# A cross-attention and feed-forward block: transposes by DMA, feed-forward units of 1024 columns, weights rounded on ScalarE

**Profiler page.** How to read it: one execution, slowest core, us unless ns; L and a number is a source line. 1 busy time by engine, 2 the same in 40 slices (tenths; PEclk the granted TensorE clock), 3 DMA queues, 4 the chain that set the end, 5 groups by cost and what they waited for, 6 DMA issues and landing times. The chain is left out here.

```text
span 714.4 us, 15849 instructions
## 1 busy us (share of the span) xinstructions
PE 671.0 (94%) x4848; PEld 377.2 (53%) x4882; DVE 590.4 (83%) x1178; ACT 458.0 (64%) x730; POOL 418.0 (59%) x427
## 2 busy tenths in 40 slices
PE   4889999999999999958999999999999999999996
PEld 3556666665666656534545454545454545454452
DVE  3478888888888888746899999999999999999983
ACT  2366665565666666652768686868686767677663
POOL 3244555444444444123777777777777777777773
PEclk9999999999999999988899999999999999999999
DMA  7234544443443433130000000000000000000000
GB/s 245 79 100 145 162 141 132 132 150 116 134 132 132 132 118 113 50 118 0 16 17 29 15 29 15 29 15 29 19 25 29 15 29 15 29 15 29 16 31 29
DMA packets 45673, 50.14 MB, mean 70 GB/s; under 512 B 3664, under 2 KB 28240, under 8 KB 45392
## 3 DMA queue, kind: packets, MB, share of 16 engines
q1 hardware_dynamic: 44832, 48.25, 21.1%
q10 hardware_dynamic: 816, 1.57, 0.6%
HBM read 41.42 MB, written 8.39 MB: 70 GB/s over the span
## 5 line engine op out<-in xcount | busy, mean ns | idle before, releaser
L326 POOL TENSOR_TENSOR h<-PT,w_in 128x512 f32<-128x512 f32 x128 | 167.1, 1316 | 51.8 <-ACT PT L483 51.6
L488 ACT ACTIVATE h<-h,quant_h 128x1024 f32<-128x1024 f32 x64 | 70.1, 1141 | 104.1 <-DVE quant_h L948 104.1
L297 POOL TENSOR_TENSOR oL<-h,oH 128x512 fp32r<-128x512 f32 x32 | 43.2, 1349 | 157.5 <-ACT oH L381 157.5
L710 PE MATMUL ST<-w_up,v_side 128*128 128x512 bf16 x511 | 132.2, 381 | 0.1
L710 PE MATMUL S<-w_up,v_side 128*128 128x512 bf16 x480 | 125.5, 381 | 5.5 <-DVE PT L923 3.5
L375 ACT ACTIVATE PT<-ST 128x1024 f32<-128x1024 f32 x64 | 65.7, 1027 | 90.8 <-PE ST L576 90.4
L727 PE MATMUL Y<-w_down,hT 128*128 128x512 bf16 x511 | 116.1, 380 | 0.2 <-ACT hT L495 0.2
L932 DVE TENSOR_REDUCE peak_c<-h 128x1 f32<-128x512 f32 x128 | 87.0, 680 | 24.4 <-POOL h L326 24.4
L332 POOL TENSOR_SCALAR w_in<-h 128x1024 bf16<-128x1024 f32 x64 | 66.6, 1047 | 54.2 <-ACT h L488 54.2
L923 DVE SCALAR_TENSOR_TENSOR PT<-S,step_x,b_up 128x512 f32<-128x512 f32 x128 | 95.5, 746 | 2.1 <-PE S L710 0.7
L926 DVE SCALAR_TENSOR_TENSOR w_in<-ST,step_x,b_up 128x512 f32<-128x512 f32 x128 | 95.1, 743 | 1.2 <-PE ST L710 0.5
(11 more groups left out here) (99 smaller groups left out, 1177.6 us busy)
## 6 DMA issues: line engine op xcount, KB each, us to landing
h<-in_x SPq DMA_DIRECT2D x32, 256.0 KB, 2.7
w_in<-in_L_ffn_gate_w SPq DMA_DIRECT2D x32, 256.0 KB, 2.9
w_in<-in_L_ffn_val_w SPq DMA_DIRECT2D x32, 256.0 KB, 3.3
w_in<-in_L_ffn_out_w SPq DMA_DIRECT2D x32, 256.0 KB, 3.7
out<-y_out SPq DMA_DIRECT2D x32, 256.0 KB, 2.0
k_side<-in_ctx SPq DMA_DIRECT2D x32, 64.0 KB, 2.4
v_side<-in_ctx SPq DMA_DIRECT2D x32, 64.0 KB, 2.8
X<-in_L_xattn_Wc ACTq DMA_DIRECT2D x1, 1024.0 KB, 6.4
```

The costliest lines, as they stand in the source:

```text
L326: pool.tensor_tensor(h[t.half][:, c, :], gate[:, c, :], val[:, c, :], ALU.mult).then_inc(h_ready, 1)
L488: act.activation(half_h, half_h, ACT.Identity, bias=ROUND, scale=quant_h[:, t.half:t.half + 1]).then_inc(hr_ready, 1)
L710: last = pe.matmul(B[c % 2], xqT[:, t.half, k * P:(k + 1) * P], w_up[:, part, k, c * 512:(c + 1) * 512], start=(k == 0), stop=(k == KD - 1))
```

**Old kernel.**

| | before |
|---|---|
| time, median of three | 711.33 us |
| the profiled execution: its own time | 716.2 us |
| the profiled execution: span | 714.4 us |
| busy PE / DVE / ACT / POOL | 94% / 83% / 64% / 59% |
| mean granted PE clock | 0.986 |
| 360 to 680 us (feed-forward): PE busy | 317.12 of 320 us |
| the same stretch, DVE / ACT / POOL | 296.18 / 228.97 / 245.94 us |
| 20 to 290 us (attention): PE busy | 259.93 of 270 us |
| one DVE maximum over 128x1024 from PSUM (L774) | 1205 ns |
| one ACT pass over 128x1024 of h (L488) | 1141 ns |
| one ACT silu over 128x512 (L483) | 620 ns |

**Task.**

```python
def bit_linear(x, w, b):
    gamma_x = jnp.clip(jnp.max(jnp.abs(x), axis=-1, keepdims=True), 1e-05, None)
    scale_x = 127.0 / gamma_x
    x_dq = jnp.clip(jnp.round(x * scale_x), -128.0, 127.0) / scale_x
    gamma_w = jnp.clip(jnp.mean(jnp.abs(w)), 1e-05, None)
    w_dq = jnp.clip(jnp.round(w / gamma_w), -1.0, 1.0) * gamma_w
    return jnp.einsum('bsd,hd->bsh', x_dq, w_dq) + b
# x: (32, 128, 512), ctx: (32, 128, 128), 4 groups of 4 heads of 32, hidden 2048
x = x + attention(layernorm(x), ctx, ctx) @ Wc.T + bc
z = layernorm(x)
gate, val = silu(bit_linear(z, gate_w, gate_b)), bit_linear(z, val_w, val_b)
x = x + bit_linear(gate * val, out_w, out_b)
```

**Modification.**

- All transposes of bf16 tiles (the ternary weights, the rounded x, the rounded h) leave PE and ACT and become DMA transposes issued by SP. hT has two buffers, and the down projection of a tile runs one turn later.
- The gate and value units are 1024 columns wide. Gate and value units take turns in three pairs of PSUM banks. DVE's bias step and peak and ACT's silu are 1024 wide; POOL's products stay 512 wide, two for each signal. The down projection alternates between two banks.
- The weights are rounded on ACT instead of DVE. Normalising x for the feed-forward layer moves from DVE to POOL, and the unrounding of the second half of h from POOL to ACT.
- In attention DVE splits the negated maxima into a rounded and a low part (`low_m`) ahead of their transpose, and `in_slot` adds the two.
- All loops are written out.

```diff
-def steps(eng, first, last, step):
-    with eng.Fori(first // 2, last // 2) as turn:
-        for half in range(2):
-            step(Tile(turn, half))
...
+        mh = sb("mh", [P, GROUPS, PER_GROUP], fp32r)
...
+        pairs = (S, ST, TD)
+        Y2 = (Y, O)
...
+            def turn_w(t):
+                chunk = t.n - WCHUNKS
+                sp.wait_ge(tern_ready, chunk + 1)
+                up = w_up[:, :, :, :].rearrange("p m k n -> p (m k) n")
+                sp.dma_start_transpose(up[:, :, chunk * P:(chunk + 1) * P],
+                                       tern[:, 0:2, :].rearrange("p m n -> p (m n)")).then_inc(w_turned, 16)
+                sp.dma_start_transpose(w_down[:, chunk, :].rearrange("p (r n) -> p r n", n=P), tern[:, 2, :]).then_inc(w_turned, 16)
...
+            def turn_x(t):
+                if t.there():
+                    sp.wait_ge(xq_ready, t.n + 1)
+                    wait(sp, up_done, (t.n - 1) * 4)
+                    sp.dma_start_transpose(xqT[:, t.half, :].rearrange("p (k n) -> p k n", n=P), xq[:, t.half, :]).then_inc(x_placed[t.half], 16)
+            def turn_h(t, part):
+                if t.there():
+                    sp.wait_ge(hq_ready[part], t.n + 1)
+                    wait(sp, down_done, t.n - 1)
+                    sp.dma_start_transpose(hT[:, t.half, part * 1024:(part + 1) * 1024].rearrange("p (k n) -> p k n", n=P),
+                                           hq[:, part * 1024:(part + 1) * 1024]).then_inc(h_placed[part], 16)
...
+            def step2(t):
+                store(t.ahead(-2))
+                turn_x(t.ahead(2))
+                turn_h(t, 0)
+                turn_h(t, 1)
+            straight(0, 1, turn_x)
+            straight(-1, 0, step2)
...
+            def ln2(t):
+                if t.there():
+                    u = t.half
+                    pool.wait_ge(rstd2_ready, t.n + 1)
+                    wait(pool, xq_ready, t.n - 1)
+                    pool.tensor_scalar(xr[:, u, :], X[:, t.n, :], minus_mean[:, t.n:t.n + 1], rstd[:, u:u + 1], ALU.add, ALU.mult).then_inc(xn2_ready, 1)
+            def add_bo(t):
+                if t.there():
+                    pool.wait_ge(xn2_ready, t.n + 1)
+                    pool.wait_ge(squared, t.n + 1)
+                    if t.n == 0:
+                        pool.wait_ge(bo_in, 16)
+                    pool.tensor_tensor(X[:, t.n, :], X[:, t.n, :], bo[:], ALU.add).then_inc(bo_added, 1)
+            def gated(t, pair):
+                if t.there():
+                    pool.wait_ge(silu_done, t.n * 2 + pair + 1)
+                    pool.wait_ge(up_read, t.n * 4 + pair * 2 + 2)
+                    wait(pool, hq_ready[0], t.n - 1)
+                    wait(pool, hq_ready[1], t.n - 1)
+                    if t.n == 1 and pair == 0:
+                        pool.wait_ge(wc_done, TILES)
+                    for c in range(2 * pair, 2 * pair + 2):
+                        last = pool.tensor_tensor(h[t.half][:, c, :], gate[:, c, :], val[:, c, :], ALU.mult)
+                    last.then_inc(h_ready, 1)
+            def unround(t):
+                if t.there():
+                    wait(pool, h_placed[0], t.n * 16)
+                    pool.wait_ge(hr_ready, t.n * 2 + 1)
+                    half_h = h[t.half][:, 0:2, :].rearrange("p c n -> p (c n)")
+                    pool.tensor_scalar(hq[:, 0:1024], half_h, -ROUND, 1.0, ALU.add, ALU.mult).then_inc(hq_ready[0], 1)
...
+            def step2(t):
+                unround(t)
+                gated(t.ahead(1), 0)
+                gated(t.ahead(1), 1)
+                root2(t.ahead(4))
+                ln2(t.ahead(4))
+                add_bo(t.ahead(1))
...
+            def round_w(t, part):
+                if part == 0:
+                    act.wait_ge(w_got[t.half], t.turn * 48 + 48)
+                    if t.n == WCHUNKS:
+                        act.wait_ge(gamma_ready, 1)
+                act.activation(w_in[:, t.half, part, :], w_in[:, t.half, part, :], ACT.Identity, bias=ROUND,
+                               scale=inv_gamma[:, part:part + 1]).then_inc(w_rounded, 1)
...
-            def place_w_up(t):
-                chunk = t.n - WCHUNKS - 1
-                act.wait_ge(w_turned, chunk * 2 + 1)
-                up = w_up[:, :, :, :].rearrange("p m k n -> p (m k) n")
-                act.activation(up[:, :, bass.ds(chunk * P, P)], T[:].bitcast(bf16).rearrange("p (m n) -> p m n", n=P),
-                               ACT.Copy).then_inc(w_up_placed, 1)
-            def place_w_down(t):
-                chunk = t.n - WCHUNKS - 1
-                act.wait_ge(w_turned, chunk * 2 + 2)
-                act.activation(w_down[:, bass.ds(chunk, 1), :].rearrange("p a n -> p (a n)"),
-                               DEN[:].bitcast(bf16)[:, 0:D], ACT.Copy).then_inc(w_down_placed, 1)
...
-            def between(t):
+            def second_pass(t):
                 exps(t, 0)
+                round_w(t, 0)
+                round_w(t, 1)
                 high_o(t.ahead(-1))
                 exps(t, 1)
                 place_k(t.ahead(2))
                 place_q(t.ahead(2))
-                signs(t)
-            def second_pass(t):
-                exps(t, 0)
-                place_w_up(t)
-                place_w_down(t)
-                high_o(t.ahead(-1))
-                exps(t, 1)
-                place_k(t.ahead(2))
-                place_q(t.ahead(2))
+                round_w(t, 2)
                 signs(t)
...
-            def place_x(t):
-                if t.there():
-                    act.wait_ge(xq_turned, t.n + 1)
-                    wait(act, gate_done, (t.n - 1) * 4)
-                    wait(act, val_done, (t.n - 1) * 4)
-                    act.activation(xqT[:, t.half, :], XT[:].bitcast(bf16)[:, 0:D], ACT.Copy).then_inc(xq_placed, 1)
-            def silu(t, c):
-                if t.there():
-                    act.wait_ge(gate_read, t.n * 4 + c + 1)
-                    act.activation(gate[:, c, :], gate[:, c, :], ACT.Silu).then_inc(silu_done, 1)
+            def silu(t, pair):
+                if t.there():
+                    act.wait_ge(up_read, t.n * 4 + pair * 2 + 1)
+                    part = gate[:, 2 * pair:2 * pair + 2, :]
+                    act.activation(part, part, ACT.Silu).then_inc(silu_done, 1)
             def round_h(t, part):
-                act.wait_ge(hquant_ready, t.n + 1)
-                half_h = h[t.half][:, 2 * part:2 * part + 2, :].rearrange("p c n -> p (c n)")
-                act.activation(half_h, half_h, ACT.Identity, bias=ROUND, scale=quant_h[:, t.half:t.half + 1]).then_inc(hr_ready, 1)
-            def place_h(t, part):
-                act.wait_ge(h_turned, t.n * 2 + part + 1)
-                wait(act, down_done, t.n)
-                if isinstance(t.n, int) and t.n == 0:
-                    act.wait_ge(wc_done, TILES)
-                act.activation(hT[:, part * 1024:(part + 1) * 1024], turn[part][:].bitcast(bf16), ACT.Copy).then_inc(h_placed, 1)
+                if t.there():
+                    act.wait_ge(hquant_ready, t.n + 1)
+                    half_h = h[t.half][:, 2 * part:2 * part + 2, :].rearrange("p c n -> p (c n)")
+                    act.activation(half_h, half_h, ACT.Identity, bias=ROUND, scale=quant_h[:, t.n % 4:t.n % 4 + 1]).then_inc(hr_ready, 1)
+            def unround(t):
+                if t.there():
+                    wait(act, h_placed[1], t.n * 16)
+                    act.wait_ge(hr_ready, t.n * 2 + 2)
+                    half_h = h[t.half][:, 2:4, :].rearrange("p c n -> p (c n)")
+                    act.activation(hq[:, 1024:2048], half_h, ACT.Copy, bias=-ROUND).then_inc(hq_ready[1], 1)
             def step2(t):
+                round_x(t.ahead(2))
+                unround_x(t.ahead(2))
                 round_h(t, 0)
                 round_h(t, 1)
                 silu(t.ahead(1), 0)
-                square(t.ahead(3))
-                round_x(t.ahead(2))
+                unround(t)
+                square(t.ahead(4))
                 silu(t.ahead(1), 1)
-                unround_x(t.ahead(2))
-                place_h(t, 0)
-                place_h(t, 1)
-                silu(t.ahead(1), 2)
-                place_x(t.ahead(2))
-                silu(t.ahead(1), 3)
...
-                    pe.wait_ge(maxed, t.n * 2 + 2)
+                    pe.wait_ge(ml_ready, t.n + 1)
...
+            def up(t, u):
+                if t.there():
+                    pair, part = divmod(u, 2)
+                    n = t.n * 4 + u
+                    if u == 0:
+                        pe.wait_ge(x_placed[t.half], t.turn * 16 + 16)
+                    wait(pe, up_read, n - 2)
+                    for c in range(2):
+                        columns = slice(pair * 1024 + c * 512, pair * 1024 + c * 512 + 512)
                         for k in range(KD):
-                            last = pe.matmul(B[c % 2], xqT[:, t.half, k * P:(k + 1) * P], w_up[:, part, k, c * 512:(c + 1) * 512],
```

(137 more changed lines are left out.)

361 lines of the change are left out of this document (140 added, 221 removed).

**After the run.** Change in run time: -6.1%.

The changed kernel takes 669.93 us (median of four runs, 669.77 to 670.41), the kernel before beside it 712.85 us (median of four). The ratio is 0.939 with a 95% interval from 0.934 to 0.944: 6.1% faster, inside the forecast range.

A forecast was written before the change was run, and what follows sets the result against it. The prediction took TensorE to bound the feed-forward stretch. From 711 us it summed feed-forward -25, second attention half -13, low half of the maxima +9, transition -8 and end +2 to 676 us, range 655 to 702.

The forecast's parts named there:

- The feed-forward stretch is bound by TensorE: Feed-forward, kernel before: a tile's 11.71 us is TensorE work, 10.4 us of products and 1.3 us of transposes and handovers.
- TensorE's floor of 10.4 us: Feed-forward, after the change: 48 products of about 0.216 us leave 10.4 us a tile as floor, not expected to be reached.
- A loop of 10.9 us through ScalarE: Feed-forward, after the change: a loop through GpSimd, VectorE and ScalarE takes 10.9 us with handovers, saving 25 us over 31 tiles.
- The low half of the maxima: Attention: two small dependent operations ahead of the transpose of the maxima cost 0.3 us a tile, plus 9 us over 32.
- The weights' transposes and rounding: Attention, second half: losing twelve transposes and VectorE's weight rounding brings a tile from 9.4 to 8.6 us, minus 13 us.
- The transition: Between attention and feed-forward, where TensorE idles 7.16 us: it starts earlier, minus 8 us.
- The end: End of the kernel: the last tile's DMA transpose adds 2 us.
- The strongest way to the other side: DMA transposes on one queue, at 13 us a tile, set the period: about 740 us; slower by over 1% given 0.08.

**Why the prediction was right, and where its steps missed.**

**The main cause.** The feed-forward turn fell from 11.71 to 10.46 us, which is 38.8 of the 46.2 us between the two profiled spans. The kernel before was held at 11.71 us by a loop from ScalarE's rounding of h through GpSimd's unroundings and products and VectorE's peaks, bias steps and scales back to the rounding. TensorE lay close under it, with 11.46 us of work a turn. The changed kernel lowers both, the loop to 10.5 us and TensorE to 10.35, and either alone gives little. With 20 transposes a tile put back on TensorE alone the changed kernel took 697.0 us instead of 669.9 (turn 11.40). With the DMA transposes alone in the kernel before it took 705.8 us instead of 712.9 (turn 11.51).

**"The feed-forward stretch is bound by TensorE."** Wrong as the limit of the kernel before, though TensorE was nearly full. Its 48 products start 0.2155 us apart and its 20 transposes 0.056, which makes 11.46 us. The remaining 0.25 us of the turn is one wait for ScalarE's rounded x. The profile's 317 busy us of 320 hide it, because the duration noted for a product (0.38 us) is longer than the distance to the next, so a share of 99% did not say that TensorE never ran dry. In the chain from rounding to rounding, on the other hand, no link waits: the first unrounding starts 1.34 us after the rounding, the second product 5.14, the peak behind it 6.44, the last peak 10.21 and the next rounding 11.71. In the run with the DMA transposes alone the same links come at 1.33, 5.13, 6.45, 10.06 and 11.57 us.

**The steps between.** Starting from the kernel before, the turn was 11.71 us; with DMA transposes 11.51; with one unrounding moved to ScalarE as well 11.91 (717.4 us); with the order of three calls changed 10.94 (688.1 us); and in the whole change 10.46. The new order alone took 29 us off without any work taken away, though 12 of them only undo what the moved unrounding had cost. The change contains a new order too. It places silu, square and the roundings of x anew, and it puts the last bias steps ahead of the first peak. The last step, 10.94 to 10.46 us, is put down to VectorE's work, units of 1024 columns and the normalisation given to GpSimd. Of this only the width was tried: undoing the width of the bias steps alone in the changed kernel cost 12.3 us, 0.41 us a turn. How the remainder divides, and what the written-out loops are worth by themselves, was not measured.

**TensorE's floor of 10.4 us.** Right. Weight loads of the down projection start 0.216 us apart, 48 products make 10.35 us, and the turn ended 0.1 us above it. It was not what held the turn: with four of the 48 products left out, 0.86 us of TensorE's work, the turn stayed at 10.46 us. The Trainium skill, page "TensorE: Matmul & The Clock Gate", section "Wait — 56ns, not 53.3ns?", gives 215.7 ns from start to start for 512 columns on the fast clock and 426.7 ns on the slow one; the trace agrees, with 0.216 us, and 0.427 us in the stretch where the granted clock was 0.50.

**A loop of 10.9 us through ScalarE would hold the turn, saving 25 us.** The right idea, a loop above TensorE's floor, but mis-sized and wrongly routed: the stretch saved 38.8 us. The prediction added up full durations and 0.3 us of handovers on top. The trace shows neighbours on one engine starting before the one ahead has ended: two products of 1.27 us take 2.50 together, two bias steps of 1.27 us start 1.19 apart. ScalarE's second silu started when VectorE's third bias step ended, not when ScalarE was free. Four of the 16 down products left out changed the turn by nothing (668.7 us), and bias steps of 512 columns did (682.2 us), so the loop runs through VectorE's bias steps. The prediction also took the loop as something new that appears once TensorE is relieved. It held the kernel before already, and the relief of TensorE alone saved 7 us.

**The low half of the maxima: plus 9 us.** Wrong. The first attention half, where nothing else of weight changed, grew by 1.0 us in 14 tiles, where 0.3 us a tile would have been 4.2. The two small operations take 0.17 and 0.18 us (L743 and L745), and in the turn looked at TensorE's weight load for the transpose of the maxima waits 0.44 us for them, where it waited 0.21 before. So the wait is longer and the turn nearly isn't, 8.47 against 8.40 us: a wait in front of one transpose isn't yet a longer turn. Where it was made up was not measured.

**The weights' transposes and rounding: minus 13 us in the second half.** Right only together with its counterpart, and that is luck. 7.8 us were measured for this half, where the two terms together made 13 - 5 = 8. But the low half cost about 1 us in the first half, not 4. If it cost as little here, which no run shows apart, the saving was 9 us and not 13, and two errors cancel.

**The transition: minus 8 us.** Wrong, it gave 3.3. The input of the first transpose of x was ready at 293.75 us, but its issue stood on SP behind the last weights' transposes until 303.37, and then it landed behind 2 MB of bias loads, 7.6 us later. With those loads issued earlier the kernel took 663.3 us, and TensorE's idle time fell from 8.12 to 2.25 us. The 8 us without a product also lowered the granted clock to 0.50 for the next 4.5 us.

**The end: plus 2 us.** 2.8 were measured. TensorE waits 5.0 us for the last transpose, and the 16 last products then take 5.9 us instead of 3.6: most of them start 0.427 us apart, at the lower clock.

**The strongest way to the other side**, DMA transposes of 13 us a tile that set the turn, did not come about. A transpose of 256 KB landed in 3.1 us and one of 128 KB in 2.5 (medians), and the down projection asks for them a turn later. In all the terms of the sum made -35 us, and the two spans differ by 46: 14 us more in the feed-forward stage and 3 more in attention than forecast, 5 less in the transition and 1 less at the end. So the forecast is 6 us from the measured time partly by luck, as errors of both signs cancel, and its account of what held the kernel before was wrong.

**What to carry to other kernels.**

When an engine is busy for nearly the whole turn, look for a loop beside it before pricing its relief: follow one turn from an operation back to itself through every engine, by start times, and add up the engine's own work by the distances from start to start. The longer of the two sets the turn, and a busy share near 100% does not tell which. Here the loop took 11.71 us and TensorE's work 11.46, and only lowering both paid. In pipelines written by hand the order of calls in each engine's queue is such a limit. A call that waits, such as a peak or a square, holds up everything behind it, and moving it can be worth more than taking work away. And a new DMA on the critical path inherits whatever its queue has in flight, so look at what is issued just ahead of it.

**What the runs showed of the hardware.**

A DMA transpose within SBUF of 128x1024 bf16 elements landed in 3.1 us (median of 64; up to 4.9) and of 128x512 in 2.5 us, and SP's queue is held for 1.23 us by each. The transposes come in small packets: the page counts 114256 under 512 bytes, against 3664 before, and the share of the DMA engines in the feed-forward window rose from 0.06 to 0.45 while the traffic rose from 22 to 88 GB/s. The Trainium skill, page "VectorE: DVE Perf Modes", section "The three transpose paths", gives 1309 ns for a 128x128 transpose by DMA and 390 ns on TensorE; no run here has a single block by DMA, but four blocks in 2.5 us and eight in 3.1 us suggest that most of the time is a fixed part. A straight line through the two gives 2.0 us for one block, an estimate from these two medians of issue to landing and longer than the page's figure.

One silu of 512 columns takes 0.62 us and one of 1024 takes 1.05; two bias steps of 512 columns start 0.66 us apart and two of 1024 start 1.19 apart. So doubling a unit's width saves about 0.13 us for each pair of VectorE's operations, and 0.19 us on ScalarE.
